# Attention by key blocks: transposed scores with a constant shift in place of row maxima and transposes

### What is the reference?

```python
q_lat = (x @ Wq_down).reshape(b, t, H, L)        # the same for k_lat, v_lat
q = concat(q_lat @ Wq_up_c, rope(q_lat @ Wq_up_e))   # the same for k
v = einsum('bthl,ld->bhtd', v_lat, Wv_up)
scores = einsum('bhqd,bhkd->bhqk', q, k) * scale
scores = where(tril, scores, -inf)
att = softmax(scores)
y = einsum('bhqk,bhkd->bhqd', att, v)            # then y @ Wc
x = layernorm(x + y @ Wc)
h1 = einsum('bsd,ehd->bseh', x, W1); h2 = einsum('bsd,ehd->bseh', x, W2)
expert_out = einsum('bseh,edh->bsed', silu(h1) * h2, W3)
out = layernorm(x + einsum('bsed,bse->bsd', expert_out, gating))
```

### What does the change do?

Scores are made once and transposed: keys on partitions (128 at a time), 512 queries in the row, K as weights and Q as the moving operand. On the diagonal a second matmul adds -30000 from a mask tile. The exponential takes a constant shift of -20 instead of the row maximum, and its output is already in the form that the product with V needs. V has a 65th column of ones for every head, so row 64 of the result is the row sum. At the end of each block of 512 queries VectorE takes the reciprocal of that row, a float32 matmul with a row of ones spreads it over 64 partitions, and VectorE copies it out and multiplies. The odd head's result goes to its 64 partitions by DMA.

```diff
@@ buffers
-    V = es_v.enter_context(nc.sbuf_tensor("V", [128, NTB, C], BF16, side="right"))
+    V = es_v.enter_context(nc.sbuf_tensor("V", [128, NTB, 16 * 65], BF16, side="right"))
...
+    S.op("vector", "memset",
+         V[:].rearrange("p t (h c) -> p t h c", c=65)[:, :, :, 64:65], 1.0,
+         inc="sv")
...
+    S.op("gpsimd", "memset", umask[:], 0.0, inc="sq")
+    S.wait("gpsimd", "sq", S.cnt["sq"])
+    for i in range(4):
+        S.op("gpsimd", "affine_select", out=umask[:, i, :], in_=umask[:, i, :],
+             compare_op=ALU.is_ge, fill=-30000.0, base=-128 * i,
+             pattern=[[1, 512]], channel_multiplier=-1,
+             inc="sq" if i == 3 else None)
...
     for hp in range(NH // 2):
         for qS in range(4):
-            qb_bias = {}
-            for qb_ in range(4):
...
-                        mrd = S.op("vector", "reduce_max",
-                                   mxs[:, hi * 8 + j:hi * 8 + j + 1],
-                                   pf[b][:, 0:wj], axis=AX, inc="sv")
...
-            stage_exp(0)
-            stage_exp(1)
-            stage_ty(0)
...
+            nkc = (qS + 1) * 4
+            for kc in range(nkc):
+                par = kc % 2
+                diag = kc - 4 * qS
                 for hi in range(2):
                     off = 64 * hi
+                    scb = hi * 2 + par
+                    S.bank_wait("tensor", scb)
+                    mm = S.op("tensor", "matmul", pf[scb][:, :],
+                              lhsT=KT[off:off + 64, hp, kc * 128:(kc + 1) * 128],
+                              rhs=QT[off:off + 64, hp, qS * 512:(qS + 1) * 512],
+                              start=True, stop=(diag < 0), inc=None)
+                    if diag >= 0:
+                        S.op("tensor", "matmul", pf[scb][:, :],
+                             lhsT=ident_bf[:], rhs=umask[:, diag, :],
+                             start=False, stop=True)
...
+                    attx = attT_bufs[hi]
+                    S.slot_wait("scalar", ("attT", hi, par))
+                    S.wait("scalar", "sp", mm)
...
+                    mex = S.op("scalar", "activation", attx[:, par, :],
+                               pf[scb][:, :], AF.Exp, bias=cshift[:, 0:1],
+                               inc="ss")
+                    S.bank_free(scb, "ss", mex)
+                    m_exp[(hi, par)] = mex
                 for hi in range(2):
...
+                    attx = attT_bufs[hi]
                     yb = 4 + hi
+                    h = 2 * hp + hi
+                    if kc == 0:
                         S.bank_wait("tensor", yb)
...
+                    S.wait("tensor", "ss", m_exp[(hi, par)])
+                    my = S.op("tensor", "matmul", pf[yb][0:65, :],
+                              lhsT=V[:, kc, 65 * h:65 * h + 65],
+                              rhs=attx[:, par, :],
+                              start=(kc == 0), stop=(kc == nkc - 1),
+                              skip_group_check=True, inc="sp")
+                    S.slot_set(("attT", hi, par), "sp", my)
+                    m_yread[(hi,)] = my
             for hi in range(2):
...
+                ybank = 4 + hi
+                bb = 6 + hi
+                par = qS % 2
+                h = 2 * hp + hi
+                S.wait("vector", "sp", m_yread[(hi,)])
+                S.slot_wait("vector", ("rzs", hi, par))
+                mrz = S.op("vector", "reciprocal", rzs[64:65, par, :],
+                           pf[ybank][64:65, :], inc="sv")
+                S.wait("tensor", "sv", mrz)
+                S.bank_wait("tensor", bb)
+                mbb = S.op("tensor", "matmul", pf[bb][0:64, :],
+                           lhsT=ones1[64:65, 0:64], rhs=rzs[64:65, par, :],
+                           start=True, stop=True, inc="sp")
...
+                S.wait("vector", "sp", mbb)
+                S.slot_wait("vector", ("bsb", hi, par))
+                mbe = S.op("vector", "tensor_copy", bsb[0:64, par, :],
+                           pf[bb][0:64, :], inc="sv")
+                S.bank_free(bb, "sv", mbe)
+                S.wait("vector", "sv", mbe)
+                if hi == 0:
+                    mtt = S.op("vector", "tensor_mul",
+                               A5[0:64, hp, qS * 512:(qS + 1) * 512],
+                               pf[ybank][0:64, :], bsb[0:64, par, :], inc="sv")
+                else:
+                    S.slot_wait("vector", ("ytmp", par))
+                    mtt = S.op("vector", "tensor_mul", ytmp[0:64, par, :],
+                               pf[ybank][0:64, :], bsb[0:64, par, :], inc="sv")
+                    S.wait("gpsimd", "sv", mtt)
+                    m_ydma = S.dma("gpsimd", A5[64:128, hp,
+                                               qS * 512:(qS + 1) * 512],
+                                   ytmp[0:64, par, :], f"yd{par}")
+                    S.slot_set(("ytmp", par), f"yd{par}", m_ydma)
+                S.slot_set(("bsb", hi, par), "sv", mtt)
+                S.bank_free(ybank, "sv", mtt)
```

More of the change, by code:

```diff
@@ L131, in build @@
     ident_f = es_all.enter_context(nc.sbuf_tensor("ident_f", [128, 128], F32))
-    m01 = es_all.enter_context(nc.sbuf_tensor("m01", [128, 128], BF16))
     pmat = es_all.enter_context(nc.sbuf_tensor("pmat_s", [128, 128], F32))
@@ L136, in build @@
     wvup = es_all.enter_context(nc.sbuf_tensor("wvup", [128, 64], BF16))
-    ones1 = es_all.enter_context(nc.sbuf_tensor("ones1", [1, 128], F32))
+    ones1 = es_all.enter_context(nc.sbuf_tensor("ones1", [128, 128], F32))
     rbuf = es_all.enter_context(nc.sbuf_tensor("rbuf", [128, 1024], F32))
     cbuf = es_all.enter_context(nc.sbuf_tensor("cbuf", [128, 1024], F32))
-    outb = es_all.enter_context(nc.sbuf_tensor("outb", [128, 2, 1024], F32))
     x1bf = es_all.enter_context(nc.sbuf_tensor("x1bf", [128, 1024], BF16))
@@ L150, in build @@
     gz = es_all.enter_context(nc.sbuf_tensor("gz", [128, 1], F32))
[L151 to L154, removed]
     lnm = es_all.enter_context(nc.sbuf_tensor("lnm", [128, 1], F32))
@@ L157, in build @@
     lnr = es_all.enter_context(nc.sbuf_tensor("lnr", [128, 1], F32))
+    cshift = es_all.enter_context(nc.sbuf_tensor("cshift", [128, 1], F32))
     for sname in ("sd", "sg", "sm", "sc", "sp", "sv", "ss", "sq",
@@ L161, in build @@
                   "sl0", "sl1", "wb0", "wb1", "u0", "u1", "ub0", "ub1",
-                  "rl0", "rl1", "ru0", "ru1", "gr0", "gr1"):
+                  "rl0", "rl1", "ru0", "ru1", "gr0", "gr1", "yd0", "yd1"):
         sems[sname] = es_all.enter_context(nc.semaphore(sname))
@@ L174, in build @@
          channel_multiplier=1)
[L175 to L180, removed]
+    S.op("gpsimd", "memset", ones1[:], 1.0)
+    S.op("gpsimd", "memset", cshift[:], -20.0, inc="sq")
     m_consts = S.cnt["sq"]
@@ L206, in build @@
     wstage = es_1.enter_context(nc.sbuf_tensor("wstage", [128, 2, NCT, 128], BF16))
-    qtmp = es_1.enter_context(nc.sbuf_tensor("qtmp", [128, 512], F32))
-    t1b = es_1.enter_context(nc.sbuf_tensor("t1b", [128, 512], F32))
-    t2b = es_1.enter_context(nc.sbuf_tensor("t2b", [128, 512], F32))
+    qtmp = es_1.enter_context(nc.sbuf_tensor("qtmp", [128, 512], F32, side="right"))
+    t1b = es_1.enter_context(nc.sbuf_tensor("t1b", [128, 512], F32, side="right"))
+    t2b = es_1.enter_context(nc.sbuf_tensor("t2b", [128, 512], F32, side="right"))
     S.dma("sync", costab[:], d["cos"], "sd")
@@ L315, in build @@
             S.wait("vector", "sp", mm)
-            mev = S.op("vector", "tensor_copy", V[:, tb, h * 64:(h + 1) * 64],
-                       pf[b][:, 0:64], inc="sv")
+            mev = S.op("vector", "tensor_copy",
+                       V[:, tb, h * 65:h * 65 + 64], pf[b][:, 0:64], inc="sv")
             S.bank_free(b, "sv", mev)
@@ L323, in build @@
     es_2 = ExitStack()
[L324 to L329, removed]
+    attTA = es_2.enter_context(nc.sbuf_tensor("attTA", [128, 2, 512], BF16))
+    attTB = es_2.enter_context(nc.sbuf_tensor("attTB", [128, 2, 512], BF16))
@@ new lines, in build @@
+    umask = es_2.enter_context(nc.sbuf_tensor("umask", [128, 4, 512], BF16))
+    rzs = es_2.enter_context(nc.sbuf_tensor("rzs", [128, 2, 512], F32))
+    bsb = es_2.enter_context(nc.sbuf_tensor("bsb", [128, 2, 512], F32))
+    ytmp = es_2.enter_context(nc.sbuf_tensor("ytmp", [128, 2, 512], BF16))
+    S.op("gpsimd", "memset", umask[:], 0.0, inc="sq")
[5 more added lines that the diff above has]
+             inc="sq" if i == 3 else None)
@@ L330, in build @@
+    m_umask = S.cnt["sq"]
+    S.wait("tensor", "sq", m_umask)
+    CSHIFT = -20.0
     attT_bufs = (attTA, attTB)
     S.wait("tensor", "sv", m_v_done)
[L332 to L335, removed]
+    m_exp = {}
+    m_yread = {}
+    m_ytt = {}
+    m_ydma = 0
     for hp in range(NH // 2):
         for qS in range(4):
-            qb_bias = {}
-            for qb_ in range(4):
-                qb = qS * 4 + qb_
-                w = (qb + 1) * 128
-                n512 = (w + 511) // 512
+            nkc = (qS + 1) * 4
```

(115 more changed lines are left out.)

### What does the profiler show before the change?

The page is one execution under the profiler, slowest core; times in us unless marked ns, Lnnn a source line. Parts: engine busy times, 40 slices in busy tenths (PEclk is TensorE's granted clock), DMA queues, the critical chain, the costliest instruction groups (busy, mean ns, idle before and its releaser), DMA issues.

```text
span 8618.1 us, 78742 instructions; the slowest of 8 cores (8589.7 to 8618.1 us)
## 1 busy us (share of the span) xinstructions
PE 5839.7 (68%) x23999; PEld 2380.1 (28%) x24366; DVE 2053.0 (24%) x4655; ACT 1203.8 (14%) x2835; POOL 299.2 (3%) x442
## 2 busy tenths in 40 slices
PE   5665555555554468768867867877886876786774
PEld 1232222222222123323323322322332332232231
DVE  4553343433343411101111111111110111111113
ACT  0013333333331000000000100000000000010000
POOL 0000000000000010010010000000001001000000
PEclk7665555555556689989989989997888998998997
DMA  3100000000001274474474475466347447447543
GB/s 42 10 8 1 1 1 1 1 1 1 1 1 37 54 142 117 113 143 122 120 139 125 121 131 125 119 127 130 109 107 145 121 117 133 123 120 134 126 117 103
DMA packets 1077376, 728.89 MB, mean 85 GB/s; under 512 B 56800, under 2 KB 957920, under 8 KB 1076720
## 3 DMA queue, kind: packets, MB, share of 16 engines
q1 hardware_dynamic: 838432, 572.61, 22.7%
q0 software_dynamic: 238544, 151.23, 13.9%
HBM read 727.91 MB, written 146.80 MB: 101 GB/s over the span
## 4 chain that ended last, share of the span: by engine, by line
PE 41%; DMA 33%; issue 9%; DVE 8%; ACT 7%; DVEq 0%; ACTq 0%; SPq 0%; POOL 0%; POOLq 0%
PE pf L868 41%; DMA w12s<-w12b 11%; DMA w3s<-w3b 8%; DMA w12s<-w12i 6%; DMA w3s<-w3p 4%; DVE mxs L868 2%; DMA w3b<-w3s 2%; ACT attTB L868 2%; ACT attTA L868 2%; DMA w12b<-w12s 2%; ACT attB L868 2%; ACT attA L868 1%; DVE rbuf L868 1%; DVE oac L868 1%; DVE lnm L868 1%
## 5 line engine op out<-in xcount | busy, mean ns | idle before, releaser
L868 PE MATMUL pf<-uA,w12s 128*128 128x512 bf16 x5518 | 1468.1, 410 | 702.0 <-DMA w12s<-w12i 370.9
L868 PE MATMUL pf<-w3s,hiddenG 128*128 128x512 bf16 x5518 | 1440.9, 410 | 632.2 <-DMA w3s<-w3b 314.6
L868 PE MATMUL pf<-x1te,w12s 128*128 128x512 bf16 x5520 | 1391.7, 394 | 7.3 <-issue 1.3
L868 DVE TENSOR_TENSOR hiddenG<-s1b,pf 128x512 bf16<-128x512 bf16 x704 | 484.0, 688 | 2812.4 <-PE pf L868 2812.4
L868 ACT ACTIVATE s1b<-pf 128x512 bf16<-128x512 f32 x704 | 420.4, 597 | 5076.7 <-PE pf L868 4894.0
L868 PEld LDWEIGHTS pf<-uA,w12s 128*128 128x128 bf16 x5632 | 543.1, 102 | 1569.0 <-issue 1131.4
L868 PEld LDWEIGHTS pf<-w3s,hiddenG 128*128 128x128 bf16 x5632 | 540.6, 103 | 1542.7 <-issue 1127.7
L868 PEld LDWEIGHTS pf<-x1te,w12s 128*128 128x128 bf16 x5632 | 573.5, 102 | 742.4 <-issue 179.2
L868 PE MATMUL pf<-KT,QT 64*128 64x512 bf16 (+3 forms) x1280 | 515.9, 533 | 302.8 <-DVE mxs L868 187.4
L868 DVE TENSOR_TENSOR oac<-pf,oac 128x512 f32<-128x512 f32 x256 | 155.9, 680 | 1957.0 <-PE pf L868 1957.0
L868 PE MATMUL pf<-attTA,V 128*64 128x128 bf16 x1088 | 172.8, 305 | 319.1 <-ACT attTA L868 319.1
(11 more groups left out here) (98 smaller groups left out, 2491.4 us busy)
## 6 DMA issues: line engine op xcount, KB each, us to landing
w12s<-w12b SPq DMA_DIRECT2D x528, 512.0 KB, 4.0
w3s<-w3b SPq DMA_DIRECT2D x528, 256.0 KB, 2.7
w12s<-w12i POOLq DMA_DIRECT2D x176, 512.0 KB, 7.0
w12b<-w12s SPq DMA_DIRECT2D x176, 512.0 KB, 4.7
w3s<-w3p POOLq DMA_DIRECT2D x176, 256.0 KB, 4.3
w3b<-w3s SPq DMA_DIRECT2D x176, 256.0 KB, 2.9
xres<-x SPq DMA_DIRECT2D x16, 512.0 KB, 3.4
out<-outb SPq DMA_DIRECT2D x16, 512.0 KB, 2.6
```

The costliest lines, as they stand in the source:

```text
L868: inst = getattr(engine, meth)(*a, **k)
```

### How fast was the old version?

| what | value |
|---|---|
| median of 2 runs | 8693.8 us (8640.38 and 8747.23) |
| the profiled execution | 8620.34 us, span of its slowest core 8618.1 us |
| spans of the 8 cores | 8589.7 to 8618.1 us |
| TensorE busy | 5839.7 us, 68% of the span |
| VectorE, ScalarE busy | 2053.0 us, 1203.8 us |
| 0 to 560 us (Q, K, V) | TensorE busy 355.75 us, mean granted clock 0.70 |
| 600 to 2640 us (attention) | TensorE 1150.23, VectorE 761.30, ScalarE 754.93 us busy, clock 0.50 |
| 2960 to 8618 us (experts) | TensorE 4198.56 us busy, clock 0.91, DMA share 0.53 |

### What was expected?

The prediction took the attention stage to be bound by the sum of its waits: steps 800, masks 60 and block ends 400 make 1260 us instead of 2040, so 8640 less 780 gives 7860 us, between 7660 and 8060.

### What happened to the run time?

The kernel now needs 7.8% less time.

The kernel after takes 7966.69 us (median of 11 runs, 7919.46 to 8103.26) against 8672.33 us of the kernel before (10 runs, 8620.93 to 8876.08): a ratio of 0.9223, 95% interval 0.9189 to 0.9257, 7.8% faster. The forecast was 7860 us, between 7660 and 8060. In some executions of any of these kernels the cores of one die, or of both, run at a lower granted clock and the time is some per cent longer: medians and ranges here are over all executions, every ratio compares only those without this (with the reordered scores two of four, with the copy for the reciprocal three of eight).

What follows compares the result with a forecast made beforehand.

Steps and rivals of the forecast that it cites:

- The stage is bound by the sum of its waits: Attention stage, 2040 us at clock 0.50: engines hand small pieces to each other, so what leaves the chain leaves the time.
- the layers after it are untouched: Expert layers behind the attention stage: no change in time, so the whole 780 us gain lies in attention.
- 320 steps: New attention stage: 8 head pairs of 40 key blocks, each a chain of score, two exponentials, V's matmul and hand-offs.
- 2.5 us a step, 800 us: Each key-block step of the new attention stage: 2.74 us as a bound, 2.5 taken because the two matmuls follow pipelined.
- Masks add one matmul on the chain in 128 steps, 60 us: Masked steps of the new attention stage: one more matmul on the chain in 128 steps, about 60 us.
- Block ends 12.6 us, 400 us: End of each of 32 blocks: TensorE waits twice for VectorE; about 6.2 us plus two reciprocals at 3.2 us each.
- Sum 1260 us: Whole new attention stage: steps 800, masks 60 and block ends 400 us, in place of 2040 us.
- About 7650 us with a cheap reciprocal, 8030 with a dear one: Kernel time if the block-end reciprocal is cheap (or the clock rises), about 7650 us; if dear, 8030 us.
- A clock that rises in the denser stream of matmuls: Attention stage: granted clock might rise above 0.50, giving a kernel time of about 7650 us.
- The way to no gain, heads that don't overlap: Attention stage: 640 steps of about 2.1 us and block ends of 17 us, 1950 us; kernel about 8540 us.

### Why was the prediction right, and where it was off?

**The main cause.** The kernel went from 8672.33 to 7966.69 us (ratio 0.9223) because the attention stage, a serial chain on TensorE's list at half clock, lost two stations: turning the probability tiles and copying them out of PSUM, and the pass for the row maxima. In the profiled executions the stage became 699.1 us shorter, and no other part gained. With the turns and copies alone left out of the kernel before, the stage fell from 2065.6 to 1146.2 us (ratio 0.8936); with the maxima alone left out, to 1624.4 us (0.9497); with both, to 696.5 us (0.8409). So leaving out the turns is worth 919 us, the maxima 441, and both together 1369 us. The change gave back half of that:

| attention stage | us |
|---|---|
| before | 2065.6 |
| before, without maxima, turns and copies | 696.5 |
| after, its key-block steps alone (no masks, no division) | 853.3 |
| the kernel after | 1366.5 |

The new key-block steps alone take 157 us more than the old flow without the two stations, although that still masked, summed and scaled on VectorE; it left out the tiles above the diagonal, and its clock was 0.59 against 0.50. How the 157 us divide is not shown. The masks on TensorE and the block ends add 513 us.

**What could be read from the trace of the kernel before.** Its groups in the stretch from 600 to 2640 us (busy us, mean ns, then idle time before them and who ended it):

```profile
L868 PE MATMUL pf<-KT,QT 64*128 64x512 bf16 (+1 forms) x1266 | 511.4, 534 | 298.3 <-DVE mxs L868 184.8 <-ACT attB L868 66.3 <-ACT attA L868 39.1
...
L868 PE MATMUL pf<-ident_bf,attA 128*128 128x128 bf16 x1081 | 172.0, 305 | 13.3 <-DVE attB L868 6.4 <-ACT attA L868 4.7 <-ACT attB L868 2.2
L868 PE MATMUL pf<-attTA,V 128*64 128x128 bf16 x1079 | 171.3, 305 | 316.8 <-ACT attTA L868 316.8
L868 PE MATMUL pf<-ident_bf,attB 128*128 128x128 bf16 x1071 | 170.5, 305 | 4.3 <-DVE attA L868 2.5 <-issue 0.2
L868 PE MATMUL pf<-attTB,V 128*64 128x128 bf16 x1071 | 169.9, 305 | 257.5 <-ACT attTB L868 257.5
```

A station's price on a serial chain can be read as its busy time on the engine that carries the chain, here TensorE, plus the idle time that it ends. Turns and copies: 172.0 + 170.5 busy and 316.8 + 257.5 waited for the copies, 916.8 us; measured 919.4. Maxima: half of the scores' 511.4 and the 184.8 waited for the reductions, 440.5 us; measured 441.2. Before those runs only 500 to 800 us were expected of the turns, because part of the waits was thought to come back elsewhere; it took the runs to show that the sum stands. For the maxima it holds part by part: without them TensorE was busy 263.3 us less and idle 177.9 us less. For the turns the close match is partly luck, as these groups of the kernel without turns and copies show:

```profile
L847 PE MATMUL pf<-attA,V 128*64 128x128 bf16 x1088 | 138.4, 308 | 36.4 <-DVE attB L847 34.6 <-DVE attA L847 1.7
L847 PE MATMUL pf<-attB,V 128*64 128x128 bf16 x1088 | 130.1, 295 | 54.9 <-DVE attA L847 33.8 <-DVE attB L847 21.1
```

The products with V took 268.5 us where the same 2176 had taken 345.4 in the kernel before, and TensorE waited 91.3 us in front of them, for VectorE's scaled tiles, where it had waited 19.1 in front of the turns: two shifts of some 75 us, which cancel. The prediction named both stations, and never priced them from these rows; it built the new stage up instead, which was enough for this change.

**Point by point.**

- *The stage is bound by the sum of its waits, and the layers after it are untouched*: right. Leaving out either station saved about its full price, and behind the stage the kernel took 5980.9 us after and 5965.7 before.
- *320 steps, one for each head pair and block of 128 keys, each a chain, because V's matmul stands before the next scores*: right, and tested. Only the order was changed, with the next scores recorded first, and the stage fell from 1366.5 to 936.2 us; where that kernel still ran at half clock, its plain step took 1.53 us in place of 2.65.
- *2.5 us a step, 800 us*: off by 53. The trace shows 2.65 us, and with masks and division left out the stage took 853.3 us. The exponential was taken from a copy of 0.59 us; it takes 0.69, and the second starts 0.58 us behind the first, so the pair takes 1.27 us. The upper bound that the prediction added up for the step, 2.74 us, held.
- *Masks add one matmul on the chain in 128 steps, 60 us*: this is the term that failed most. Both heads' masks are on the chain, since head B's holds up the second exponential: 3.69 - 2.65 = 1.04 us a step, 133 us.
- *Block ends 12.6 us, 400 us*: nearly right, 11.84 us and 379, and by luck. For the reciprocal of 512 elements the prediction had no row, only bounds of 0.68 and 5.6 us; it took 3.2, near their middle, and 3.355 was measured (with a copy in its place the stage lost 171.8 us). The float32 matmul was put at 1.6 us from a row that shows half of one, and took 1.93; on the other side, the second head's copy and product do not hold up the next scores, which start at 1725.22 us, 0.24 us before that copy.
- *Sum 1260 us*: measured 1366.5, the step and mask terms together 126 us too low, the block ends 21 too high. The kernel came out at 7967 us, inside 7660 to 8060, with a forecast of 7860. The base of 8640 us was one of two runs at hand; the median of ten was 8672.
- *About 7650 us with a cheap reciprocal, 8030 with a dear one*: these ends do not follow from the prediction's own terms. 64 reciprocals of 0.68 or 5.6 us in place of 3.2 give about 7700 and 8015 us.
- *A clock that rises in the denser stream of matmuls*, held out for the low end: it did not rise in the kernel after, which stayed at 0.50 through the stage at 63% TensorE busy. It does rise when the order is changed.
- *The way to no gain, heads that don't overlap*: did not happen. The second exponential starts at 1726.51 us, the first head's product at 1726.76, beside it.

**Why it gained no more.** The block ends leave TensorE waiting 2.70 and 5.28 us, twice for a reciprocal on one partition; the steps leave it waiting for ScalarE; and the clock stayed at half. That the waits keep the clock down is not shown: without masks and division the stage had no such block ends and stayed at 0.50 too. With the next scores ahead of the product TensorE was granted 1.00 in parts of the longer blocks, and 0.50 again at the block ends and in the blocks that have diagonal steps only; the mean was 0.68. That order was expected to save 145 us at half clock and saved 430. As an estimate from its steps at 0.50, about 270 of these come from the order itself and some 160 from the clock. No run held the clock fixed, but a block of eight steps that stayed at 0.50 by itself took 31.0 us, where the same block takes 37.2 in the kernel after and 25.7 in the reordered one once the clock rises. The Trainium skill ("TensorE: Matmul & The Clock Gate", Part 1: The HAM clock gate) says that the throttled state is the default and that activity releases it, with levels of 1.2 and 2.4 GHz. The trace agrees in the two levels, 0.50 and 1.00 in its stretches; in the reordered kernel TensorE was also busy without a gap from 1411 to 1417 us and stayed at 0.50.

### What carries over to other kernels?

Price each station of a serial chain by its busy time on the carrying engine plus the idle time that it ends there; here that gave 917 and 441 us for stations that measured 919 and 441, the first with two shifts of some 75 us that cancelled, so expect it to be off by that much. Price what comes in its place the same way, above all work on few partitions at the end of a block, and count every mask in front of the point where two heads meet. Then look at the order on the engine that carries the chain: issuing the next key block's scores ahead of this one's product was worth 430 us with not one operation changed, some 270 of them, by estimate, without the rise of the clock that came with it.

### What was not expected of the hardware?

- The reciprocal's pace. One element a partition took 164 ns in the kernel before, 512 on a single partition took 3355 ns after: (3355 - 164) / 511 = 6.2 ns an element, where a reduction's time rose by 1.04 ns an element (284 ns at 128, 685 ns at 512). The Trainium skill ("VectorE: DVE Perf Modes", First, the fixed hardware budget) names an iterative divide with a repeat count of 8; as an estimate from that count at 1.04 ns, 512 elements would take 4.3 us. The trace shows a ratio of 6, so the measurement decides.
- The clock. The kernel after sat at 0.50 for the whole stage at 63% TensorE busy, and so did the same kernel without masks and division at 65% and with a copy for the reciprocal at 73%; the reordered kernel, at 67%, reached 1.00 within single blocks. What in the stream makes the difference stays open.
- The float32 matmul. Each shows as two records of about 1.07 us at half clock (128 for 64 in the stage), and the pair takes 1.93 us.
- How cleanly the removals add: 441.2 + 919.4 = 1360.6 us against 1369.1 for both at once, though the granted clock was 0.50 in the kernel before, 0.54 without the turns and 0.59 without both.
